# Rows routed on the chip and sorted by expert, in an image and text block with windowed attention and a top-2 mixture of experts

## What was changed

The expert layer isn't done on tiles of neighbouring rows any more. Two lists are made in device memory: one of the 13 rest tiles, one of the first 12 window tiles. For each row VectorE works out, from the two chosen experts, its two places in a list sorted by expert with each expert's part padded to whole tiles of 128; GpSimd scatters each normalised row to both places by indirect DMA. Pairs of sorted tiles ("units", 16 for each list) are loaded, transposed, put through the one expert that owns the tile (its number read to a register), and stored. GpSimd fetches each row's two results back by indirect DMA, and VectorE adds them with their weights. The last 4 window tiles go densely through all experts. Expert, gate and score matmuls are plain float32 with no split. The softmax subtracts the maximum on VectorE, takes one exp for 8 heads, and sums on VectorE. The rest tiles' gates are all done in the prologue; the embedding runs three groups ahead. The program is unrolled. The first list's units stand in supersteps 1 to 5, the second list's behind the last superstep.

```diff
+NR = RT + 1
+NW = 12
+ND = PAIRS - NW
+SLOTS = ((2 * NREST + NE * (P - 1)) // P, (2 * NW * P + NE * (P - 1)) // P)
+UNITS = tuple((n + 1) // 2 for n in SLOTS)
+U_ALL = sum(UNITS)
+TILES = (NR, NW)
+NS = 2 * max(UNITS)
+AHEAD = 3
...
+        ROUTED = (6, 24)
+        FILL = ((), (0,), (1, 2, 3), (4, 5, 6, 7), (8, 9, 10, 11), (12, 13, 14, 15), (), ())
...
+            def send(n, i):
+                pool.wait_ge(m["at_ready"], n + 1)
+                wait(pool, f"d_fill{n}", 16)
+                rows = RLAST if n == 0 and i == RT else P
+                for k in range(2):
+                    pool.indirect_dma_start(
+                        out=sorted_x[n], in_=norm_2[0:rows, i], in_offset=None,
+                        out_offset=bass.IndirectOffsetOnAxis(
+                            ap=at[n][0:rows, k * TILES[n] + i:k * TILES[n] + i + 1], axis=0),
+                    ).then_inc(m[f"d_sent{n}"], 16)
+            def fetch(n, i):
+                rows = RLAST if n == 0 and i == RT else P
+                if i == 0:
+                    for slot in range(3):
+                        wait(pool, f"d_ys{slot}", 16 * len([u for u in range(units_of(n)[-1] + 1) if u % 3 == slot]))
+                for k in range(2):
+                    j = 2 * (i + n * NR) + k
+                    wait(pool, "yg_used", j - 5)
+                    pool.indirect_dma_start(
+                        out=yg[j % 6][0:rows], in_=sorted_y[n], out_offset=None,
+                        in_offset=bass.IndirectOffsetOnAxis(
+                            ap=at[n][0:rows, k * TILES[n] + i:k * TILES[n] + i + 1], axis=0),
+                    ).then_inc(m[f"d_yg{j % 6}"], 16)
...
+            for s in range(NG):
+                g, a, b = s + 1, 2 * s, 2 * s + 1
+                if g < NG:
+                    inverse_deviation("rstd1", 2 * g, ST_1 + 2 * g)
+                    if s == 0:
+                        for i in range(0, 6):
+                            send(0, i)
+                    inverse_deviation("rstd1", 2 * g + 1, ST_1 + 2 * g + 1)
+                    if s == 0:
+                        for i in range(6, NR):
+                            send(0, i)
+                inverse_deviation("rstdw", a, ST_W + a)
+                if g < NG:
+                    last_v_part(g)
+                else:
+                    for i in range(3, 6):
+                        fetch(0, i)
+                inverse_deviation("rstdw", b, ST_W + b)
+                if s == 6:
+                    for i in range(NW):
+                        send(1, i)
+                    for i in range(3):
+                        fetch(0, i)
+            for i in range(6, NR):
+                fetch(0, i)
+            for i in range(NW):
+                fetch(1, i)
...
+                for b in range(2):
+                    wait(act, "max_done", 2 * t + b + 1)
+                    act.activation(prob[:, :, b], prob[:, :, b], ACT.Exp).then_inc(m["exp_done"], 1)
...
+            def take_sorted_x(u):
+                act.wait_ge(m["xsT_done"], u + 1)
+                wait(act, "y_done", u - 1)
+                copy(xsT[u % 2][:].rearrange("p a b -> p (a b)"), XT[:]).then_inc(m["xsT_taken"], 1)
+            def take_sorted_y(u):
+                act.wait_ge(m["y_done"], u + 1)
+                wait(act, f"d_ys{u % 3}", 16 * (u // 3))
+                copy(ys[u % 3][:].rearrange("p a b -> p (a b)"), YB[:]).then_inc(m["y_taken"], 1)
...
+                    dve.tensor_reduce(neg_max[:, b], score, AX_X, ALU.max,
+                                      negate=True).then_inc(m["max_part"], 1)
+                    wait(dve, "max_part", 2 * t + b + 1)
+                    dve.tensor_tensor(prob[:, :, b], score,
+                                      neg_max[:, b].unsqueeze(2).to_broadcast([P, 8, WIN]),
+                                      ALU.add).then_inc(m["max_done"], 1)
...
+            def combine(n, i):
+                rows = slice(0, RLAST if n == 0 and i == RT else P)
+                acc = (rst_at(i) if n == 0 else win_at(i))[rows]
+                for k in range(2):
+                    j = 2 * (i + n * NR) + k
+                    dve.wait_ge(m[f"d_yg{j % 6}"], 16 * (j // 6 + 1))
+                    if k == 1:
+                        wait(dve, "yg_used", j)
+                    dve.scalar_tensor_tensor(out=acc, in0=yg[j % 6][rows], scalar=weight[n][rows, k, i:i + 1],
+                                             in1=acc, op0=ALU.mult, op1=ALU.add).then_inc(m["yg_used"], 1)
...
+            top_two(PAIRS - 2)
+            top_two(PAIRS - 1)
+            for r in range(6, NR):
+                combine(0, r)
+            dense_weights()
+            for d in range(ND):
+                for c in range(CH):
+                    dense_experts(d, c)
+            for t in range(NW):
+                combine(1, t)
...
-                        q = [part[:, c, 2 * j + b].rearrange("p h q -> p (h q)") for part in (q_hi, q_lo)]
-                        k = [part[:, c, 2 * j + b].rearrange("p h k -> p (h k)") for part in (k_hi, k_lo)]
-                        i = split_product(SP_[:, b, D * c:D * (c + 1)], [(q, k)])
+                        i = pe.matmul(SP_[:, b, D * c:D * (c + 1)],
+                                      q_bd[:, c, 2 * j + b].rearrange("p h q -> p (h q)"),
+                                      k_bd[:, c, 2 * j + b].rearrange("p h k -> p (h k)"), start=True, stop=True)
...
+            def sorted_in(u):
+                pe.wait_ge(m[f"d_xs{u % 3}"], 16 * (u // 3 + 1))
+                wait(pe, "xsT_taken", u)
+                for n in range(2):
+                    for k in range(KD):
+                        i = pe.transpose(XT[:, P * (KD * n + k):P * (KD * n + k + 1)],
+                                         xs[u % 3][:, n, P * k:P * (k + 1)], ident)
+                i.then_inc(m["xsT_done"], 1)
+            def owners_of(u):
+                n, i = list_of(u)
+                if i == 0:
+                    pe.wait_ge(m["owner_ready"], n + 1)
+                return [pe.value_load(owner[n][0:1, 2 * i + j:2 * i + j + 1], min_val=0, max_val=(NE - 1) * D)
+                        for j in range(2)]
+            def sorted_experts(u, own):
+                pe.wait_ge(m["xsT_taken"], u + 1)
+                wait(pe, "y_taken", u)
+                if u == 0:
+                    pe.wait_ge(m["d_exp"], 16)
+                    pe.wait_ge(m["at_ready"], 1)
+                for n in range(2):
+                    for k in range(KD):
+                        i = pe.matmul(YB[:, D * n:D * (n + 1)], xsT[u % 2][:, KD * n + k],
+                                      e_raw[:, k, bass.ds(own[n], D)], start=(k == 0), stop=(k == KD - 1))
+                i.then_inc(m["y_done"], 1)
+            def dense_experts(d, c):
+                x = CH * d + c
+                wait(pe, "chunk_used", x - 1)
+                w = slice(512 * c, 512 * (c + 1))
+                for k in range(KD):
+                    i = pe.matmul((PR[:], SP_[:, 0])[x % 2], x2T_dense[:, d, k], e_raw[:, k, w],
+                                  start=(k == 0), stop=(k == KD - 1))
+                i.then_inc(m["chunk_done"], 1)
...
+            for t in (PAIRS - 2, PAIRS - 1):
+                transpose_norm2(token(t), NW, PAIRS)
+                pe.wait_ge(m["logit_taken"], t + 1)
+                window_logits(t, PAIRS)
+            first = units_of(1)[0]
+            own = owners_of(first)
+            sorted_in(first)
+            for u in units_of(1):
+                if u + 1 < U_ALL:
+                    sorted_in(u + 1)
+                sorted_experts(u, own)
+                if u + 1 < U_ALL:
+                    own = owners_of(u + 1)
+            for d in range(ND):
+                for c in range(CH):
+                    dense_experts(d, c)
```

More of the change, by code:

```diff
@@ L121, in fusion_kernel @@
         cT_lo = sb("cT_lo", [P, 2, 2, WIN], F32R)
[L124 to L137, removed]
+        norm_2 = sb("norm_2", [P, NR, D])
+        x2T = sb("x2T", [P, 2, KD, P])
+        x2T_dense = sb("x2T_dense", [P, ND, KD, P])
+        logit = sb("logit", [P, NR, NE])
+        top8 = sb("top8", [P, NR, 8])
+        topi = sb("topi", [P, NR, 8], U32)
+        topf = sb("topf", [P, 2, NR])
+        place = sb("place", [P, 2, NE * NR])
+        both = sb("both", [P, NE * NR])
+        run = sb("run", [P, NE * NR])
+        rank = sb("rank", [P, NE * NR])
+        above = sb("above", [P, NE * NR])
+        n_tiles = sb("n_tiles", [P, NE])
+        ends = sb("ends", [P, NE])
+        starts = sb("starts", [P, NE])
+        picked = sb("picked", [P, 2, NE * NR])
+        at_f = sb("at_f", [P, 2 * NR])
+        at = [sb(f"at{n}", [P, 2 * NR], U32) for n in range(2)]
+        passed = sb("passed", [P, NS * NE])
+        owner_f = sb("owner_f", [P, NS])
+        owner = [sb(f"owner{n}", [P, NS], I32) for n in range(2)]
+        gap = sb("gap", [P, NR])
+        den = sb("den", [P, NR])
+        weight = [sb(f"weight{n}", [P, 2, NR]) for n in range(2)]
```

(259 more changed lines are left out.)

1005 lines of the change are left out of this document (397 added, 608 removed).

## The computation

```python
h = concat([cls, patches @ W_lin.T + b_lin]) + pos       # 32 x 37 rows of 256
h = concat([h, txt])                                     # 32 x 114 rows
h = h + attention(layernorm(h)[:, :64]) @ Wo             # 16 heads of 16; rows 64 to 113 get 0
n = layernorm(h)
w, sel = top_k(n @ gate_w.T, 2); w = softmax(w)          # 2 of 8 experts a row
h = h + sum(w[e] * (n @ expert_w[e].T) for e in sel)
```

## The kernel as it stood

| | |
|---|---|
| time, median of 3 | 347.61 us (347.05 to 347.82) |
| span of the profiled execution | 345.9 us |
| TensorE matmul busy | 326.5 us (94%) |
| VectorE busy | 260.4 us (75%) |
| ScalarE busy | 226.1 us (65%) |
| GpSimd busy | 181.7 us (53%) |
| 16 DMA engines | 14.05 MB moved |

### One profiled run, no edit

How to read it: one execution, slowest core, us unless ns; L and a number is a source line. 1 busy time by engine, 2 the same in 40 slices (tenths; PEclk the granted TensorE clock), 3 DMA queues, 4 the chain that set the end, 5 groups by cost and what they waited for, 6 DMA issues and landing times.

```text
span 345.9 us, 7908 instructions
## 1 busy us (share of the span) xinstructions
PE 326.5 (94%) x2502; PEld 285.0 (82%) x2502; DVE 260.4 (75%) x665; ACT 226.1 (65%) x783; POOL 181.7 (53%) x372
## 2 busy tenths in 40 slices
PE   1669899999999999999999999999999999999995
PEld 1448878988998889888889898988898898887874
DVE  4476888877878686869686968686868778788775
ACT  1556768865697669765986499739974897672100
POOL 5477760797147914692368317750866066634140
PEclk9959999999999999999999999999999999999999
DMA  7960200001000100020001000200000000000000
GB/s 239 404 219 2 63 22 1 17 15 54 16 17 14 52 15 12 3 66 15 0 15 66 15 0 15 64 17 0 15 15 0 15 15 17 15 19 16 17 15 23
DMA packets 9168, 14.05 MB, mean 41 GB/s; under 512 B 1108, under 2 KB 6484, under 8 KB 8970
## 3 DMA queue, kind: packets, MB, share of 16 engines
q1 hardware_dynamic: 8432, 12.95, 11.1%
q10 hardware_dynamic: 720, 0.91, 0.8%
HBM read 10.11 MB, written 3.74 MB: 40 GB/s over the span
## 4 chain that ended last, share of the span: by engine, by line
PE 88%; ACT 3%; DVE 3%; POOL 2%; DMA 2%; issue 1%; SPq 0%; DVEq 0%; POOLq 0%
PE expert_bank L930 45%; PE proj_bank L930 10%; PE proj_bank L964 7%; PE score_bank L930 6%; PE value_bank L1030 5%; PE score_bank L1019 4%; PE small_bank L930 3%; PE small_bank L947 3%; PE norm_t_bank L936 2%; DMA wlin<-wlinT 2%; ACT prob L470 1%; PE small_bank L1038 1%; PE norm_t_bank L979 1%; PE small_bank L972 1%; DVE v_rest L749 1%; ACT v_bd L437 1%
## 5 line engine op out<-in xcount | busy, mean ns | idle before, releaser
L930 PE MATMUL expert_bank<-e_hi,x_hi 128*128 128x512 f32 x232 | 99.6, 429 | 1.5 <-DVE e_lo L793 1.5
L930 PE MATMUL expert_bank<-e_hi,x_lo 128*128 128x512 f32 x232 | 92.2, 398 | 0.0
L930 PE MATMUL expert_bank<-e_lo,x_hi 128*128 128x512 f32 x232 | 92.0, 397 | 0.0
L470 ACT ACTIVATE prob<-score_bank,neg_max 128x64 f32<-128x64 f32 x256 | 76.4, 352 | 4.7 <-DVE neg_max L707 4.6
L670 DVE SCALAR_TENSOR_TENSOR win<-expert_bank,wfull,win 128x256 f32 (+1 forms) x128 | 61.5, 480 | 9.8 <-PE expert_bank L930 3.5
L470 ACT ACTIVATION_READ_ACCUMULATOR prob<-score_bank,neg_max 128x1 f32 x256 | 63.0, 246 | 0.0
L670 DVE SCALAR_TENSOR_TENSOR rst<-expert_bank,wfull,rst 128x256 f32<-128x256 f32 (+1 forms) x104 | 49.6, 477 | 16.3 <-PE expert_bank L930 13.0
L309 POOL TENSOR_TENSOR ve<-mv,eps_col 128x1 f32<-128x1 f32 x32 | 7.2, 223 | 94.9 <-DVE mv L640 94.9
L930 PEld LDWEIGHTS expert_bank<-e_hi,x_lo 128*128 128x128 f32 x232 | 44.0, 189 | 10.7
L930 PEld LDWEIGHTS expert_bank<-e_hi,x_hi 128*128 128x128 f32 x232 | 44.1, 190 | 9.9 <-DVE e_lo L793 1.9
L930 PEld LDWEIGHTS expert_bank<-e_lo,x_hi 128*128 128x128 f32 x232 | 44.3, 191 | 5.9
(11 more groups left out here) (102 smaller groups left out, 794.9 us busy)
## 6 DMA issues: line engine op xcount, KB each, us to landing
xg<-xT SPq DMA_DIRECT2D x8, 432.0 KB, 3.2
e_raw<-expT SPq DMA_DIRECT2D x4, 512.0 KB, 7.9
out_win<-win SPq DMA_DIRECT2D x16, 128.0 KB, 1.7
out_rest<-rst SPq DMA_DIRECT2D x12, 128.0 KB, 1.7
rst<-rest SPq DMA_DIRECT2D x1, 1280.0 KB, 11.4
wlin<-wlinT SPq DMA_DIRECT2D x2, 384.0 KB, 6.9
win<-txt_win SPq DMA_DIRECT2D x2, 378.0 KB
w_raw<-wqkvo ACTq DMA_DIRECT2D x1, 512.0 KB, 7.7
```

The source lines that it names most:

```text
L470: i = act.activation(prob[:, c, b], SP_[:, b, WIN * c:WIN * (c + 1)], ACT.Exp, bias=neg_max[:, b, c:c + 1], accum_out=ssum[:, c, b:b + 1])
L930: i = pe.matmul(out, lhs, rhs, start=(n == 1), stop=(n == 3 * len(terms)))
```

## Forecast, written ahead of the run

TensorE was taken as the bound, losing about 110 us. A 45 us prologue and supersteps of 24 to 25 us reach 215 us; last superstep 30, units 32, fetches with last sum and store 22 give near 298 us, range 270 to 328.

## Timing with the edit

Slower: a run takes 78.2% more time than it did.

The changed kernel takes 618.6 us (617.0 to 623.1, 5 runs) against 347.61 us before. The ratio is 1.782, with a 95% interval from 1.776 to 1.788: 271 us slower.

What follows compares the result with a forecast made beforehand.

Steps and rivals of the forecast that it cites:

- the bound: Wherever the change acts: TensorE bounds the kernel, its 696 expert matmuls taking about 160 us of the 346.
- A superstep takes 24 to 25 us: Supersteps without the old expert matmuls: about 23 us of TensorE and the softmax's hand-overs, 24 to 25 us against 36.
- Units cost 1.3 us each and fit in: TensorE's work per unit: 4 matmuls of 256 columns and 4 transposes of 128, about 1.3 us; 32 units 42 us.
- GpSimd needs 0.9 us for an indirect transfer: Scatters and fetches on GpSimd: 0.9 us each, taken between 0.6 us and the 1.7 us of a store.
- The last superstep takes 30 us: Last superstep: GpSimd emits 24 scatters and 6 fetches before finishing the last norms, stretching it to some 30 us.
- Sixteen units take 32 us, then the fetches 22 us: After the last superstep: 16 units at about 2 us, 32 us; then 24 fetches, last sum and store, about 22 us.
- A prologue of 45 us: Before the supersteps: a prologue of 45 us, with superstep 6 ending near 215 us.
- The way named for a slower time: GpSimd needs 2 us or more per indirect transfer, supersteps 27 us, end near 355 us; chance of slower 0.07.

## Afterwards

### Why the prediction was wrong

The main cause of the 271 us is that taking the old expert work away gave next to nothing back, while the sorted route's own work came on top of what was left: with no expert applied at all the changed kernel took 389.2 us against 347.6 us before, and applying the experts by the sorted route cost 229 us more.

The step that failed first is the bound: the forecast took TensorE, busy 94% of the time before, as the bound wherever its expert matmuls were, and gave a superstep without them 24 to 25 us. When 464 of the 696 expert matmuls were taken out of the kernel before and nothing else was changed, 107 us of TensorE work went away and the time fell from 347.6 to 341.0 us. Beneath the matmuls lay a second chain of nearly the same length: scores, maximum, exp, transposes, values, context, projection and back, with VectorE's weighted sums. In the changed kernel with no expert applied, a superstep still took 37.8 us, of which the steps of the other engines that nothing hides had some 18 us, where the forecast allowed 1 or 2 us. The change also rewrote the softmax, and no run has the old attention without experts, so how much of the 37.8 us the new one adds stays open.

- "A superstep takes 24 to 25 us." It took 48 us in supersteps 1 to 5. Without any expert work it took 37.8 us, and with idle matmuls that kept TensorE's clock up 36 us, 4.8 us of it those matmuls' own. Over the seven supersteps before the last, the forecast had 170 us and the trace 340 us. This is the largest miss.
- "Units cost 1.3 us each and fit in." The 4 matmuls alone took 1.73 us where the forecast had 0.84 us, since the 24 records of an embedding were read as 24 matmuls and are 12. The five supersteps that hold units are each some 10 us longer than without any expert work (48.3 against 37.7 us), but not in step with their number: the one with a single unit took 47.4 us, those with four 47.8 to 48.5 us. The single unit has 7 us of the chain, with its matmuls at half clock. Elsewhere TensorE waited 20.6 us in all for ScalarE to empty the one bank that takes the units' results; no run tried a second bank. The price of the matmuls wasn't the main cause: with the matmuls of units and scores in one pass, the kernel took 607.7 us, 11 us less.
- Not in the sum at all: the granted clock. It was 0.99 to 1.00 in all supersteps before and 0.69 to 0.89 in supersteps 0 to 6 after, because TensorE now pauses. Six output projection matmuls took 0.71 us at full clock and 1.65 us at half. With TensorE's waits filled by idle matmuls, the kernel without experts fell from 389.2 to 375.3 us. The Trainium skill, "TensorE: Matmul & The Clock Gate", section "HAM oscillation — how this bites in real kernels", describes a TensorE whose waits, there for transfers, drop its clock again and again. Here the waits are mostly for other engines, and the trace agrees in kind (0.71 where matmuls were made cheaper, 0.84 with the dearer ones).
- "GpSimd needs 0.9 us for an indirect transfer." It was 0.96 us and 0.30 us until the next, 1.27 us: right in kind. What failed is what stood behind them. 26 scatters made superstep 0 53 us long; without the transfers it was 36 us, and the whole 67 us shorter. The Trainium skill, "DMA: Bandwidth & Descriptors", section "Latency and other measured facts", gives about 1 us to the first byte for GpSimd's transfers; the trace's 0.96 us on GpSimd and 2.4 us from a scatter's issue to landing don't show that number by itself.
- "The last superstep takes 30 us." It was 83 us until the first unit of the second list ran. VectorE's sums of the first list, whose fetches stood behind 24 scatters on GpSimd, came before the attention's own steps, and the second list's loads stood behind the last store of the first list's rows. Changing only the order of the queues at the end, with all work kept, made the kernel 48 us faster.
- "Sixteen units take 32 us, then the fetches 22 us." The units took 60 us: nine loads from device memory, 30 us in all, stood on the chain. Behind them the 16 dense chunks took 27.5 us, which the forecast counted in TensorE's work but left out of the end's sum, and the last fetches and sums 33 us, since only six results' buffers exist and VectorE frees them after the dense tiles.
- "A prologue of 45 us." It was 78 us: the gates of the rest tiles went back and forth between ScalarE and TensorE, the last ones 2.0 us apart, at a clock of 0.58, and the routing arithmetic followed. Nothing was run to part this further; the 389.2 us without experts hold all of it.
- The way named for a slower time, GpSimd at 2 us for a transfer, did not happen. The kernel was slower without it.

In sum: of the 271 us lost, 42 us show with no expert applied, and the longer prologue alone is worth that much. The other 229 us come from applying experts. 91 us of those go when the indirect transfers are left out and the order of the queues is changed. The other 139 us remain with everything in its order; between the traces of that run and of the one without experts, 49 us of them lie in supersteps 1 to 5 and 90 us behind the start of the last superstep. What in those stretches costs them was not split by runs.

### What to carry to other kernels

Removing work from an engine at 94% or 100% pays only as far as the chain beneath is shorter: before designing a replacement, remove the work alone in a cut kernel and look at the time (here 107 us removed gave 6.6 us). Work that fills gaps cost next to nothing here and kept TensorE's clock up; its replacement must fill the same gaps without new waits. Put slow in-order transfers, and the waits for them, behind what the next stage needs in every queue, and count a float32 matmul's records against the code before pricing one.

### What the runs showed of the hardware

Less TensorE work made the remaining work slower: with one-pass matmuls the granted clock in supersteps 1 to 5 fell from 0.84 to 0.71, TensorE's untouched work there took 122 us instead of 98, and the kernel gained 11 us where 62 us had been counted. In reverse, 88 matmuls on ones in each superstep, read by nobody, made the kernel without experts 14 us faster. A float32 matmul of 256 columns took 0.43 us at the full clock (4 in 1.73 us) and stands in the trace as two records. An indirect transfer of 128 rows of 1 KB held GpSimd for 0.96 us, and the next one started 0.30 us later, for scatters and fetches alike.
